# Edge sums of a graph network: one writing step for 500 edges in place of two for 250, row fetches seven groups ahead, running counts looked up as two bf16 parts

## What was changed

- A group of 500 edges is summed as one: `same` holds, for tile j, its comparison with all tiles 0 to j of the group, `add_up` takes ten matmuls a group in place of six, and `in_group` counts earlier edges of the same target in the whole group.
- The adding writes of a group are one step of four indirect DMAs, which waits for the step of the group before: ten steps in place of 20.
- Source rows are fetched seven groups ahead in GpSimd's order (`EARLY`); the ring of x still has four slots, and a fetch waits until its slot was read.
- The running counts are kept as a bf16 value and a bf16 rest, which VectorE makes (`rest`), and each look-up is two bf16 matmuls in place of an f32 one.
- On TensorE `add_up` of the first half stands ahead of the second look-up of the next group, and both halves wait for all messages of the group.

```diff
...
     RB = 4
+    EARLY = 7
     FIRST = 2 * GE
...
         above = sb("em_above", [NH, NH])
+        before = sb("em_before", [TE, GE])
         ones = sb("em_ones", [NH, LO])
         zero_b = sb("em_zero_b", [P, S * LO], BF16)
         zeros = F.x[0:ZP, 0, 0:2, :].rearrange("p j d -> p (j d)")
         hot_hi = sb("em_hot_hi", [TE, 2, M, NH], BF16)
         hot_lo = sb("em_hot_lo", [TE, 2, M, LO], BF16)
-        hot_hi_t = sb("em_hot_hi_t", [NH, 2, S, BE])
-        run = sb("em_run", [NH, 2, S, LO])
+        hot_hi_t = sb("em_hot_hi_t", [NH, 2, S, BE], BF16)
+        run = sb("em_run", [NH, 2, S, LO], BF16)
+        run_rest = sb("em_run_rest", [NH, 2, S, LO], BF16)
         in_block = sb("em_in_block", [TE, 2, M])
...
         hid = sb("em_hid", [P, 2, HC, GE])
-        earlier = sb("em_earlier", [TE, BE])
-        same = sb("em_same", [TE, 2, G, BE])
-        junk = sb("em_junk", [TE, S, G, BE])
+        earlier = before[:, GE - BE:GE]
+        at_tile = [TE * j * (j + 1) // 2 for j in range(G + 1)]
+        same = sb("em_same", [TE, 2, at_tile[G]])
+        junk = sb("em_junk", [TE, S, G, BE], BF16)
+        junk_g = sb("em_junk_g", [TE, BT, GE], BF16)
+        in_group = sb("em_in_group", [TE, BT])
         skip = sb("em_skip", [TE, 2, G])
...
             pool.memset(K["dst_col"][:, NT:], 0)
-            pool.memset(earlier[:, :], 1.0).then_inc(masks_set, 1)
+            pool.memset(before[:, :], 1.0).then_inc(masks_set, 1)
             pool.memset(above[:, :], 1.0).then_inc(masks_set, 1)
             pool.iota(iota_hi[:, :], [[1, NH]], base=0, channel_multiplier=0,
                       allow_small_or_imprecise_dtypes=True).then_inc(const_ready, 1)
             pool.iota(iota_lo[:, :], [[1, LO]], base=0, channel_multiplier=0,
                       allow_small_or_imprecise_dtypes=True).then_inc(const_ready, 1)
             pool.wait_ge(masks_set, 2)
-            pool.affine_select(out=earlier[:, TE:BE], in_=earlier[:, TE:BE], compare_op=ALU.is_gt, fill=0.0,
+            pool.affine_select(out=before[:, GE - TE:GE], in_=before[:, GE - TE:GE], compare_op=ALU.is_gt, fill=0.0,
                                base=0, pattern=[[-1, TE]], channel_multiplier=1).then_inc(const_ready, 1)
             pool.affine_select(out=above[:, :], in_=above[:, :], compare_op=ALU.is_gt, fill=0.0,
                                base=0, pattern=[[1, NH]], channel_multiplier=-1).then_inc(const_ready, 1)
             for b in range(RB):
-                for c in range(NB):
-                    open_slot(pool, K, put[b][c], 32)
+                open_slot(pool, K, put[b], 16 * G)
...
-            def add(t, c):
+            def add(t):
                 b = t.slot(RB)
                 pool.wait_ge(put_idx_ready, t.g + 1)
-                pool.wait_ge(rows_ready, t.g * NB + c + 2)
-                if c == 0:
-                    before = t.ahead(-1)
-                    pool.wait_ge(put[before.slot(RB)][1], before.round(RB) * 32 + 32)
-                else:
-                    pool.wait_ge(put[b][0], t.round(RB) * 32 + 32)
+                pool.wait_ge(rows_ready, t.g * NB + NB + 1)
+                if t.g >= 1:
+                    last = t.ahead(-1)
+                    pool.wait_ge(put[last.slot(RB)], (last.round(RB) + 1) * (16 * G))
                 pool.sem_inc(passed, 1)
-                for j in range(c * BT, (c + 1) * BT):
+                for j in range(G):
                     pool.indirect_dma_start(agg0[:, :], IOA(put_idx[:, b, j:j + 1], 0), rows[:, b, j, :], None,
                                             bounds_check=N - 1, oob_is_err=False,
-                                            compute_op=ALU.add).then_inc(put[b][c], 16)
-
-            for t in steps[0:RB]:
+                                            compute_op=ALU.add).then_inc(put[b], 16)
+
+            for t in steps[0:EARLY]:
                 fetch(t)
             pool.wait_ge(zeroed, 16 * ZN)
             for t in steps:
-                add(t, 0)
-                if t.ahead(RB).exists():
-                    fetch(t.ahead(RB))
-                add(t, 1)
+                add(t)
+                if t.ahead(EARLY).exists():
+                    fetch(t.ahead(EARLY))
             for b in range(RB):
-                for c in range(NB):
-                    pool.wait_ge(put[b][c], 32 * (1 + (NG - b + RB - 1) // RB))
+                pool.wait_ge(put[b], (1 + (NG - b + RB - 1) // RB) * (16 * G))
...
+            def rest(t, c):
+
+                dve.wait_ge(run_ready, t.g * NB + c + 1)
+                dve.tensor_tensor(run_rest[:, c, :, :].rearrange("h s l -> h (s l)"),
+                                  p_hist[:, :, :].rearrange("h s l -> h (s l)"),
+                                  run[:, c, :, :].rearrange("h s l -> h (s l)"), ALU.subtract).then_inc(rest_ready, 1)
+
             def read(t, c):
...
                 for j in range(G):
-                    at = t.g * GE + (j // BT) * BE
-                    ins = dve.tensor_scalar(same[:, b, j, :], key_row[0][0:TE, bass.ds(at, BE)],
+                    n = (j + 1) * TE
+                    ins = dve.tensor_scalar(same[:, b, at_tile[j]:at_tile[j] + n],
+                                            key_row[0][0:TE, bass.ds(t.g * GE, n)],
                                             K["dst_f"][:, bass.ds(t.g * G + j, 1)], None, ALU.is_equal)
                 ins.then_inc(same_ready, 1)
                 dve.wait_ge(same_ready, t.g + 1)
                 for j in range(G):
-                    n = (j % BT + 1) * TE
-                    ins = dve.scalar_tensor_tensor(out=junk[:, 0, j, 0:n], in0=same[:, b, j, 0:n], scalar=1.0,
+                    n, end = (j % BT + 1) * TE, at_tile[j + 1]
+                    ins = dve.scalar_tensor_tensor(out=junk[:, 0, j, 0:n], in0=same[:, b, end - n:end], scalar=1.0,
                                                    in1=earlier[:, BE - n:BE], op0=ALU.mult, op1=ALU.mult,
                                                    accum_out=in_block[:, j // BT, j % BT:j % BT + 1])
+                for j in range(BT, G):
+                    n = (j + 1) * TE
+                    ins = dve.scalar_tensor_tensor(out=junk_g[:, j - BT, 0:n], in0=same[:, b, at_tile[j]:at_tile[j] + n],
+                                                   scalar=1.0, in1=before[:, GE - n:GE], op0=ALU.mult, op1=ALU.mult,
+                                                   accum_out=in_group[:, j - BT:j - BT + 1])
                 ins.then_inc(counted, 1)
                 dve.wait_ge(counted, t.g + 1)
-                dve.tensor_scalar(skip[:, b, :].rearrange("p (c t) -> p c t", c=NB), in_block[:, :, 0:BT], 0.5,
-                                  float(SKIP), ALU.is_gt, ALU.mult).then_inc(skip_ready, 1)
+                dve.tensor_scalar(skip[:, b, 0:BT], in_block[:, 0, 0:BT], 0.5, float(SKIP), ALU.is_gt, ALU.mult)
+                dve.tensor_scalar(skip[:, b, BT:G], in_group[:, :], 0.5, float(SKIP), ALU.is_gt, ALU.mult) \
+                   .then_inc(skip_ready, 1)
                 dve.wait_ge(skip_ready, t.g + 1)
-                for c in range(NB):
-                    dve.wait_ge(put[t.slot(RB)][c], t.round(RB) * 32)
+                dve.wait_ge(put[t.slot(RB)], t.round(RB) * (16 * G))
                 dve.tensor_tensor(put_idx[:, t.slot(RB), :], skip[:, b, :], K["dst_f"][:, bass.ds(t.g * G, G)], ALU.add) \
...
                     one_hots(t.ahead(1), 0)
+                    rest(t.ahead(1), 0)
                 dve.wait_ge(h_shifted, t.g + 1)
...
                     one_hots(t.ahead(1), 1)
+                    rest(t.ahead(1), 1)
                     norm.scales(dve, t.ahead(1).g, t.ahead(1).slot(2))
...
             one_hots(t, 0)
+            rest(t, 0)
             statistics(t)
             read(t, 0)
             one_hots(t, 1)
+            rest(t, 1)
             norm.scales(dve, 0, 0)
...
                 b = t.slot(2)
-                act.wait_ge(put[t.slot(RB)][c], t.round(RB) * 32)
+                act.wait_ge(put[t.slot(RB)], t.round(RB) * (16 * G))
                 act.wait_ge(s_mm, t.g * NB + c + 5)
...
                 pe.wait_ge(hots_ready, t.g * NB + c + 1)
-                pe.wait_ge(run_ready, t.g * NB + c + 1)
+                pe.wait_ge(rest_ready, t.g * NB + c + 1)
                 pe.wait_ge(look_read, t.g * NB + c + 1)
                 for s in range(S):
                     for jj in range(BT):
-                        mm = pe.matmul(p_look[s][:, jj, :], hot_hi_t[:, c, s, jj * TE:(jj + 1) * TE], run[:, c, s, :],
-                                       start=True, stop=True)
+                        hot = hot_hi_t[:, c, s, jj * TE:(jj + 1) * TE]
+                        pe.matmul(p_look[s][:, jj, :], hot, run[:, c, s, :], start=True, stop=False)
+                        mm = pe.matmul(p_look[s][:, jj, :], hot, run_rest[:, c, s, :], start=False, stop=True)
                 mm.then_inc(looked_up, 1)
...
                 b = t.slot(2)
-                pe.wait_ge(m_ready, t.g * NB + c + 1)
```

(17 more changed lines are left out.)

## The program it belongs to

```python
def _mlp2(x, W1, b1, W2, b2):
    return jax.nn.relu(x @ W1 + b1) @ W2 + b2

def _L0_gnn_ref(node_feat, edge_feat, src, dst, We1, be1, We2, be2, Wn1, bn1, Wn2, bn2, eps):
    e = _mlp2(edge_feat, We1, be1, We2, be2)                         # 5000x256 -> 512 -> 256
    msg = jax.nn.relu(node_feat[src] + e)
    out_h = jax.ops.segment_sum(msg, dst, num_segments=N_NODES)      # <- agg0 of the kernel
    return _mlp2((1.0 + eps[0]) * node_feat + out_h, Wn1, bn1, Wn2, bn2)

h = jnp.maximum(_layernorm(x, axis=-1), 0.0)
x = x + _L0_gnn_ref(h, edge_attr_256, src, dst, L0_gnn_We1, L0_gnn_be1, L0_gnn_We2, L0_gnn_be2,
                L0_gnn_Wn1, L0_gnn_bn1, L0_gnn_Wn2, L0_gnn_bn2, L0_gnn_eps)
...
```

## The kernel as it stood

| | before |
|---|---|
| time, median of 3 runs | 1865.31 us (1859.78 to 1866.08) |
| time of the profiled execution | 1864.58 us |
| span in the trace | 1862.5 us |
| TensorE busy | 1321.1 us (71%) |
| VectorE busy | 904.1 us (49%) |
| ScalarE busy | 531.4 us (29%) |
| GpSimd busy | 1042.3 us (56%) |
| first read of agg0 by the next stage | 332.0 us from the start of the span |
| adding writes of the edge stage (line 621) | 40 issues, 80.0 us |

### Its profile

The page is one execution under the profiler, slowest core; times in us unless marked ns, Lnnn a source line. Parts: engine busy times, 40 slices in busy tenths (PEclk is TensorE's granted clock), DMA queues, the critical chain, the costliest instruction groups (busy, mean ns, idle before and its releaser), DMA issues. The chain is left out here.

```text
span 1862.5 us, 18970 instructions
## 1 busy us (share of the span) xinstructions
PE 1321.1 (71%) x5158; PEld 956.1 (51%) x5158; DVE 904.1 (49%) x2546; ACT 531.4 (29%) x1095; POOL 1042.3 (56%) x794
## 2 busy tenths in 40 slices
PE   6939970799989999999936555560798936426652
PEld 4626650466656666666625444440565625425542
DVE  5717760344454444444335444442566677524663
ACT  2413330233323333333212222220444410026300
POOL 6026554787247655500047888887665208866287
PEclk9979995899989999999967777775677765557665
DMA  8963322345434444444133444433222003432044
GB/s 268 262 173 68 66 43 24 119 142 150 145 112 140 137 142 150 143 153 139 69 78 57 60 60 61 60 54 61 59 53 58 23 0 37 46 60 69 8 47 46
DMA packets 176611, 169.63 MB, mean 91 GB/s; under 512 B 111365, under 2 KB 137268, under 8 KB 176564
## 3 DMA queue, kind: packets, MB, share of 16 engines
q0 software_dynamic: 120960, 54.07, 19.0%
q1 hardware_dynamic: 47553, 107.89, 18.7%
q10 hardware_dynamic: 8051, 7.14, 1.3%
HBM read 84.12 MB, written 88.01 MB: 92 GB/s over the span
## 5 line engine op out<-in xcount | busy, mean ns | idle before, releaser
L1182 PE MATMUL nn_p_o<-nn_w,nn_hid 128*128 128x256 f32 x1248 | 281.8, 384 | 9.6 <-ACT nn_hid L1115 9.6
L1164 PE MATMUL nn_p_h<-nn_h_t,nn_w 128*128 128x512 f32 (+1 forms) x640 | 278.4, 588 | 0.9 <-DVE nn_h_t L1076 0.9
L1182 PEld LDWEIGHTS nn_p_o<-nn_w,nn_hid 128*128 128x128 f32 x1248 | 235.5, 191 | 48.6 <-issue 16.8
L2043 POOL DMA_INDIRECT out_x<-a_rows,a_idx x80 | 174.6, 2182 | 77.2 <-issue 76.0
L1164 PEld LDWEIGHTS nn_p_h<-nn_h_t,nn_w 128*128 128x128 f32 x640 | 121.3, 191 | 135.3 <-issue 133.3
L1283 POOL DMA_INDIRECT out_x<-rl_rows,rl_put_idx x80 | 159.8, 1998 | 29.1 <-issue 27.4
L621 POOL DMA_INDIRECT agg<-em_rows,em_put_idx x40 | 80.0, 2000 | 167.2 <-issue 157.0
L1536 POOL DMA_INDIRECT as_x<-out_x,as_idx x80 | 112.4, 1405 | 65.0 <-issue 34.7
L119 POOL DMA_DIRECT2D token<-ident x20 | 11.1, 560 | 214.5 <-POOLq L85 142.7
L374 POOL DMA_INDIRECT rec_by_node<-rc_c_out,rc_c_idx x80 | 95.6, 1195 | 56.1 <-POOL rc_c_idx L368 38.7
L1091 DVE TENSOR_TENSOR nn_x<-nn_x,nn_p_o 128x512 f32<-128x512 f32 x80 | 54.9, 688 | 145.8 <-PE nn_p_o L1182 141.6
(11 more groups left out here) (253 smaller groups left out, 2568.7 us busy)
## 6 DMA issues: line engine op xcount, KB each, us to landing
agg<-nn_x SPq DMA_DIRECT2D x5, 4000.0 KB, 47.1
nn_x<-in_x SPq DMA_DIRECT2D x39, 512.0 KB, 5.2
nn_agg<-agg SPq DMA_DIRECT2D x39, 512.0 KB, 6.8
x_by_node<-nn_x SPq DMA_DIRECT2D x39, 512.0 KB, 3.0
out_x<-nn_x SPq DMA_DIRECT2D x39, 512.0 KB, 7.3
em_ef_t<-in_edge_attr_t ACTq DMA_DIRECT2D x10, 500.0 KB, 7.6
rc_got<-node_table,rc_idx POOLq DMA_INDIRECT x80, 3.5
rec_by_node<-rc_c_out,rc_c_idx POOLq DMA_INDIRECT x80, 4.2
```

The lines of the kernel that those rows point to most:

```text
L1164: mm = pe.matmul(p_h[k][:, 0:n], w1[:, c, k * P:(k + 1) * P], h_t[:, b, c, 0:n], start=(c == 0), stop=(c == DC - 1))
L1182: mm = pe.matmul(p_o[c][:, jj, :], hid[:, b, k, j * P:(j + 1) * P], w2[:, k, :], start=(k == 0), stop=(k == HC - 1))
L2043: pool.indirect_dma_start(out[:, :], IOA(idx[:, b, j:j + 1], 0), rows[:, b, j, :], None, bounds_check=N - 1, oob_is_err=False, compute_op= ...
```

## Forecast, written ahead of the run

GpSimd's chain of landing waits bounded the edge stage; once merged, TensorE's last rows would end it near 280 us. With 4 us for the zero fill, 332 - 284 = 48 us saved gave 1818 us, range 1803 to 1837.

## Measured

New time over old: 0.9714, so faster.

| | before | after |
|---|---|---|
| time, median of 4 runs | 1865.69 us (1859.78 to 1868.94) | 1810.36 us (1807.82 to 1814.58) |
| ratio, 95% interval | | 0.9714 (0.9685 to 0.9744) |
| span in the trace | 1862.5 us | 1812.1 us |
| first adding write | 122.8 us | 124.2 us |
| first read of agg0 by the next stage | 332.0 us | 279.7 us |

The kernel became 2.9% faster. In a second set of runs of the same two kernels, the ratio was 0.9742 (0.9715 to 0.9769). Of the 50.4 us between the spans the edge stage gives 52.3, and what follows it is 1.9 us longer. The medians lie 55.3 us apart, as the profiled execution of the changed kernel, 1814.6 us, was the slowest of its four.

The account below looks back on a forecast made before the run.

Parts of the forecast that it names:

- The size of a step: GpSimd's chain of adding writes: a merged group takes 14.2 us, about 16 with a fetch behind it.
- the prediction's chain alone: GpSimd's ten merged write steps by themselves: 147 us instead of 206, next stage starting near 273 us.
- The order of the two limits: End of edge stage: TensorE's rows of group 9, ready near 262 us, end it near 280, after the chain's 273.
- TensorE's group: TensorE after its restart: four groups at about 22 us each, the last taking 13.
- TensorE's head start and its stop: TensorE gets ahead before the fill ends, waits for the first group's landing at 137 us, finishes group 4 about 24 us later.
- the estimate of 4 us: Zero fill of agg0: extra fetches sharing the full DMA engines may delay it by 4 us.
- The late TensorE term: Edge stage's last rows on TensorE: group 9 ready near 262 us, so the stage ends near 280.
- The slower side: Added VectorE work and later m_ready wait stretch six groups from 21.5 to over 32 us: about 1875 us, chance 0.03.

## Looking back

### Why the prediction was right, and which of its terms were off

**The main cause: ten landing waits are gone.** The prediction said that a chain of adding writes sets the end of the stage and that merging two steps a group into one takes a landing of about 5 us from each group. That is what happened: the chain took 155.6 us where it had taken 209.2, 53.6 us less. With only a wait put back in the middle of each group's four writes, so that there were 20 steps again, the kernel took 1869.7 us and was 0.4% slower than the kernel before (1861.2 us beside it); its waits inside the chain were 50.4 us longer than the changed kernel's, and the chain 51.3 us longer (206.9 against 155.6 us). In the other direction, fetching seven groups ahead in the old kernel, with its 20 steps, brought nothing: 1865.0 us, a ratio to the same 1861.2 us of 1.0026.

The Trainium skill, "DMA: Bandwidth & Descriptors", section "Anatomy of one DMA — SWDGE (gpsimd) path", says that a DMA's fixed cost, about 2 us, is mostly the wait for its completion. The trace shows such a wait, but a longer one: 4.96 us pass on GpSimd between the end of the fourth issue and the next step, and how much of that is transfer and how much confirmation it does not split. The same page, "Rules for kernel authors", asks that an accumulating DMA wait for an earlier one to the same bytes; that is why each of these steps waits, but no run here left the wait out to show it.

**The size of a step: a little too small.** Predicted were 14.2 us without a fetch behind it and 16 with one; measured were 13.8 to 15.2 (mean 14.8) and 16.1 to 17.3 (mean 16.6). An adding write took 2.13 us on GpSimd instead of 2.00. So the chain took 155.6 us from the first write to the next stage's first read, where the prediction's chain alone, from 122.8 to 273 us, came to about 150. Its 206 us for the old chain was itself a sum of steps; the trace has 209.2 to that read.

**The order of the two limits: this step failed.** The prediction put TensorE last: the rows of the last group, group 9, would be ready at 262 us, its writes would go out at once, and the wait for group 8's landing would no longer matter. The changed kernel has ScalarE's copies of the rows of groups 8 and 9 here:

```profile
244.04 0.58 ACT L847 COPY em_rows<-em_p_s 125x512 f32<-125x512 f32 x1 [2.02 <-PE em_p_s L938]
...
258.03 0.58 ACT L847 COPY em_rows<-em_p_s 125x512 f32<-125x512 f32 x1 [1.77 <-PE em_p_s L938]
```

Group 9's rows were ready at 258.6 us and its writes went out at 262.88, when those of group 8 had landed. The chain was last, by 4.3 us. TensorE's group was mis-sized: predicted 22 us, measured 202.66 - 182.09 = 20.6; four such groups took 6 us less, and the last group 14.0 us in place of 13. This is one whole group on TensorE (messages, look-up, counts, hidden layer, sums, and the second look-up and sums up to the next messages):

```profile
182.09 7.07 PE L925 MATMUL em_p_m<-em_w,em_hid 128*125 128x256 f32 x32
189.00 0.27 PE L898 MATMUL em_p_look<-em_run,em_hot_hi_t 80*125 80x256 bf16 x1
...
189.88 0.60 PE L904 MATMUL em_p_hist<-em_hot_lo,em_hot_hi 125*80 125x256 bf16 x4
190.32 6.87 PE L914 MATMUL em_p_h<-em_ef_t,em_w 128*128 128x500 f32 x16
197.03 3.19 PE L938 MATMUL em_p_s<-em_m,em_same 125*125 125x256 f32 x14
...
201.37 1.46 PE L938 MATMUL em_p_s<-em_m,em_same 125*125 125x256 f32 x6
202.66 7.07 PE L925 MATMUL em_p_m<-em_w,em_hid 128*125 128x256 f32 x32
```

The look-up (189.00 to 189.88) takes 0.88 us, where four f32 matmuls took 1.73 in the changed kernel with its counts put back to f32. Twice a group that is 1.7 us saved, not 1.4. And the 0.82 us in which TensorE stood before the second half of the sums, once a group before, is covered by the look-up that now lies between the halves (this order was not undone alone). These two more than outweigh the four more matmuls in the sums (predicted at 2 us, about 1.7 by the rows), so that the group is shorter than the 21.5 us of before, not longer.

**TensorE's head start and its stop: right.** TensorE gets ahead before the fill ends and then stands still. The prediction let the targets of group 4 wait for the first group's landing, at 137 us, and group 4 end 24 us later, at 161. The rows:

```profile
139.22 0.16 DVE L738 TENSOR_TENSOR em_put_idx<-em_skip,dst_f 125x4 int32<-125x4 f32 x1 [26.97 <-DMA agg<-em_rows,em_put_idx]
...
145.19 0.07 DVE L683 DVE_READ_ACCUMULATOR em_junk<-em_src_row,em_src_f,em_before 125x1 f32 x1
...
145.96 0.44 PE L898 MATMUL em_p_look<-em_run,em_hot_hi_t 80*125 80x256 bf16 x1 [24.32 <-DVE em_run_rest L690]
```

VectorE stood 26.97 us for that landing until 139.2 us, worked through what was queued behind it, and TensorE, released by `run_rest`, resumed at 145.96; the messages of group 5 began at 161.5, and the rows of group 4 were ready at 162.4. The stop is still there, from about 121 to 146 us, but TensorE is a group further when it comes.

**The other two parts matter because TensorE is close behind.** With the fetches four groups ahead again the chain grew by 13.0 us, as TensorE restarted with group 4 instead of group 5 and the write of group 8 had to wait for its rows; the time was 1818.2 us, a ratio to before of 0.9776 where the changed kernel had 0.9714 and 0.9742 in two sets of runs. Its interval (0.9753 to 0.9798) overlaps the second's, so the times alone do not show this loss; the chain does. With the counts in f32 again, in the kernel with fetches seven ahead, the chain grew by 6.6 us and the time was 1821.3 us, a ratio of 0.9788. These ratios lie 6 to 14 us above those of the changed kernel, against 56 to 61 us with the ten landings put back, of which 51.3 lie in the chain and the rest, in the profiled execution, ahead of its first write. The fetches count only since the chain has become short enough for TensorE to be the next limit, as they brought nothing in the old kernel. That the same holds for the counts is argued from the order of the limits; they were not tried in the old kernel.

**The zero fill: the estimate of 4 us lies in the measured range.** The prediction allowed 4 us for the added fetches beside the fill and named no row for them. The first write went out 1.4 us later than before in one pair of executions and 6.8 us later in the other (124.2 after 122.8, 126.8 after 120.0). How much of that are the three groups of fetches beside the fill is open.

**Sum.** Predicted were 48 us saved in the stage and 1818 us; measured were 52.3 us and 1810.4 us, with what follows the stage unchanged to 2 us. The forecast end of the stage, 284 us with 4 us allowed for the fill, came from TensorE; the measured 279.7 came from the chain. The chain was under-sized by some 6 us, and TensorE's last rows were put 3.4 us too late. The late TensorE term hid the short chain, so the closeness of the sum is in part luck. The slower side, a group stretched to over 32 us by VectorE's added work and the later wait for messages, did not come near: VectorE's work a group rose from 15.3 to 18.3 us, the 3 us that were estimated (28.47 of 40 us at 21.5 us a group, then 35.61 of 40 at 20.6), and stayed below TensorE's 20.6. The 1875 us given for that side are a few us short of its own sum: six groups longer by 10 us, on top of 1818, make 1878.

### What to carry to other kernels

Where ordered writes each wait for the one before to land, count the landings: merging steps removes one landing each (5 us here), while taking overlapped work such as fetches out of the same queue only lays the wait bare. Before adding up what a shorter chain gives, compute the next limit's end for the last items too, here within 4.3 us, as that decides which side changes still count. And measure the start of such a chain apart from its length: both repeated to 3 us in the same kernel. The start, though, lay 11 us earlier when only the fetch depth was changed, which nearly hid a chain that had become 13 us longer, and 8 us later with a wait added that does nothing before the first write.

### What the runs showed of the hardware that was not expected

Eight matmuls of 256 columns in bf16 took 0.88 us where four in f32 took 1.73: one f32 matmul replaced by two bf16 ones cost half on TensorE. One factor is a matrix of 0 and 1 here, so that only the counts had to be split. The granted clock was 1.00 in both stretches.

The first write behind the 20 MB zero fill went out between 112.8 and 132.0 us in eight executions of six kernels, and while the last part of the fill is under way the 16 DMA engines are mostly idle. In the changed kernel the windows (busy PE, PEld, DVE, ACT, POOL, clock, DMA share, GB/s) before the first write at 124.2 us are:

```profile
105.00:110.00 5.00, 5.00 (x15) 2.64 (x14) 4.93 (x26) 2.22 (x4) 0.00 (x0) 1.00 0.79 194
...
115.00:120.00 5.00, 5.00 (x25) 4.33 (x24) 0.00 (x0) 0.89 (x2) 0.00 (x0) 1.00 0.29 104
120.00:125.00 5.00, 1.64 (x8) 1.09 (x6) 0.00 (x0) 0.00 (x0) 0.83 (x1) 1.00 0.14 49
```

From 120 to 125 us the engines were busy 14% on average, while GpSimd still waited for the fill. Whether the fill can be cut up so that it ends earlier, and the chain with it, wasn't tried.
